# Two-layer cross-attention on eight cores: the second input's load on ScalarE's queue, and a new order of the steps

## The chip, the cores and the metric

The kernel runs on all eight cores of one Trainium2 chip, two of the sixteen batch entries on each, with no traffic between cores. The metric is the device time of the slowest core, in microseconds. The engines are TensorE (PE), VectorE (DVE), ScalarE (ACT), GpSimd (POOL) and SyncE (SP), which only issues transfers.

## The reference, cut to what matters

All in fp32. Layer 0 is an attention between channels' positions with a 16-wide key; layers 1 and 2 are the first two blocks of a transformer's cross-attention with 16 heads of 128, each with a bias key and value appended, followed by an MLP.

```
# layer 0, x1 = x, x2 = context, per batch entry [128, 256]
q = x1^T Wq^T + bq;  k = Wk x2 + bk;  v = Wv x2 + bv      # 16-wide q, k
x = v softmax(q k)^T + x1
# layers 1 and 2
h  = layer_norm(x)
qh, kh, vh = h wq + bq, context wk + bk, context wv + bv  # 16 heads of 128
kh, vh = kh with bias_k appended, vh with bias_v appended # 129 keys
x = x + softmax(qh kh^T / sqrt(128)) vh wo + bo
# MLP
x = x + gelu(layer_norm(x) w_fc1 + b_fc1) w_fc2 + b_fc2
```

## The kernel before

**Precision.** Most matmuls are made from two parts of each operand, a rounded `hi` and the remainder `lo`, in three passes hi·hi, hi·lo, lo·hi. ACT makes the hi parts (step `split_hi`, L630), DVE or POOL the lo parts (step `split_lo`, L294). The context's parts come from four PE transposes of `cin` (PE step `context`, L469), a copy by ACT (`context`, L633) and a subtraction by DVE (`context`, L725).

**Tiling.** The weights come in pieces of 128 x 1024 words (512 KB): `k`, `v`, `q` and `o`, 0 to 3 for the four groups of four heads in layer 1, 4 to 7 in layer 2, and `v 8`, `v 9` for the MLP. A ring of seven raw slots takes them. A load issued as the n-th waits until the lo part of the piece loaded seven before it is made. On PE, the grains `k j`, `v j`, `q j` are half a piece each (12 matmuls, or 6 wider ones): piece n gives grains 2n and 2n+1. They alternate between two PSUM banks, so each grain waits for the evacuation of the grain two before it (ACT for k, DVE for v and q). A unit (0 to 15) is one group of heads with one batch entry, taken through `scores`, `max` (DVE), `exps` (ACT), `recip` (DVE), `norm` (POOL), `transposes` (PE, copied by ACT), `values` (PE; DVE adds the bias), `ctx_hi` (ACT), `ctx_lo` (DVE) and `outputs` (PE).

**Order.** Each engine has a list written out by hand in `ORDER`, and runs it in that order. Semaphores make each step wait for what it needs. SP's list issues the transfers, and a wait in it holds all later ones: `keep_bias_v` (L338) waits for POOL's `bias_rows` step (L387); `row n` (L344) loads the value bias of group n and for n of 3 or more waits for an evacuation of v. On ACT's list the first step, `first_words`, is a load of 2 KB that nothing in the computation reads.

**The start.** PE runs 8 filler matmuls (`warm`, L463) until `cin` is in, then `context`, the layer-0 keys (L475, which need `l0w`), 4 fillers, the layer-0 queries (L482, which need `x`), layer-0 values, and scores for both entries (L495). Layer 0 runs on through DVE's `l0_max` (L742), ACT's `l0_exps` (L652), DVE's `l0_norm` (L749), PE's transposes (L507), ACT's copy (L658) and `l0_out` (L515), with the grains of the keys put between. DVE's `l0_out` adds to x, and `stats`, `rstd` (POOL), `xn` (DVE, L774), `norm_out` (PE transposes, L522; DVE scaling, L783), `norm_hi` (ACT, L675) and `norm_lo` (DVE) make the input of the queries. The same chain stands ahead of layer 2 and, without the parts, ahead of the MLP.

The two places of the code that the diff touches besides `ORDER`:

Of the kernel before, what the change touches and what calls it, by code (L numbers as in the profile page):

```python
# [58 lines left out]
def last_unit(n):  # L59
# [15 lines left out]
        l0_transposes 0, k 1, l0_transposes 1, l0_out 0, l0_out 1, k 2, k 3, norm_out 0 0, k 4, norm_out 0 1, k 5,  # L75
        q 0, q 1, q 2, scores 0, q 3, v 0, scores 1, v 1, transposes 0, scores 2, q 4, v 2, scores 3, values 0,
        transposes 1, v 3, q 5, k 6, scores 4, values 1, transposes 2, q 6, q 7, k 7, values 2, transposes 3, v 4,
        outputs 0, scores 5, values 3, v 5, scores 6, transposes 4, v 6, outputs 1, transposes 5, scores 7, values 4,
        v 7, outputs 2, transposes 6, values 5, outputs 3, k 8, values 6, transposes 7, outputs 4, outputs 5,
        values 7, v 8, outputs 6, v 9, outputs 7, k 9, k 10, k 11, norm_out 1 0, norm_out 1 1, k 12, k 13, q 8, q 9,  # L80
        q 10, q 11, scores 8, k 14, q 12, scores 9, transposes 8, q 13, values 8, scores 10, k 15, transposes 9,
        scores 11, q 14, q 15, values 9, transposes 10, v 10, v 11, v 12, scores 12, values 10, v 13, scores 13,
        transposes 11, outputs 8, outputs 9, scores 14, values 11, transposes 12, v 14, outputs 10, transposes 13,
        values 12, scores 15, v 15, values 13, transposes 14, outputs 11, transposes 15, values 14, outputs 12,
# [7 lines left out]
        split_hi q 3, ctx_hi 0, split_hi v 3, k 6, split_hi o 0, ctx_hi 1, transposes 2, split_hi k 4, split_hi o 1,
        k 7, exps 4, split_hi q 4, transposes 3, exps 5, ctx_hi 2, transposes 4, split_hi o 2, exps 6, split_hi v 4,
        ctx_hi 3, split_hi o 3, transposes 5, exps 7, transposes 6, ctx_hi 4, ctx_hi 5, split_hi q 5, transposes 7,
        k 8, split_hi k 5, ctx_hi 6, ctx_hi 7, split_hi k 6, split_hi v 5, k 9, k 10, k 11, split_hi k 7,
        norm_hi 1 0, norm_hi 1 1, k 12, split_hi v 6, k 13, split_hi q 6, exps 8, k 14, split_hi o 4, transposes 8,
        exps 9, split_hi q 7, exps 10, transposes 9, ctx_hi 8, k 15, exps 11, transposes 10, ctx_hi 9, split_hi v 7,
        exps 12, split_hi o 5, split_hi o 6, exps 13, transposes 11, ctx_hi 10, split_hi o 7, exps 14, transposes 12,
        ctx_hi 11, transposes 13, exps 15, ctx_hi 12, transposes 14, gelu_table, transposes 15, ctx_hi 13, ctx_hi 14,
        ctx_hi 15, split_hi v 8, gelu 0 0 0, gelu 0 0 1, gelu 0 1 0, split_hi v 9, gelu 0 1 1, gelu 1 0 0,  # L100
        gelu 1 0 1, gelu 1 1 0, gelu 1 1 1""",
    "vector": """
# [817 lines left out]
```

## Time and profile before

| what | us |
|---|---|
| median of 3 runs | 161.74 |
| lowest and highest run | 161.42, 163.34 |
| profiled execution, its own time | 161.06 |
| span of its slowest core (7), first to last instruction | 159.3 |
| spans of cores 0 to 6 | 158.4, 157.6, 158.5, 158.5, 158.5, 157.9, 159.0 |

The profile is of one execution, on its slowest core. The profiled execution's own time lies 1.8 us over its span: what comes before the first and after the last instruction. PE busy counts the time in which at least one matmul is under way.

### The profile page before, as it was taken

The numbers are of one execution on the slowest core, as the hardware profiler recorded it, in microseconds if no ns is written. First come the engines' busy times: TensorE is split into PE (matmuls) and PEld (weight loads), VectorE is DVE, ScalarE is ACT, GpSimd is POOL, SyncE is SP. The second block draws the span as 40 slices with busy tenths as digits, with TensorE's granted clock in tenths as the row PEclk, the third lists the DMA queues.
The fourth block names the chain that finished last, engine by engine and source line by source line (L and its number), as shares of the span: only waits on it lengthen the run. The fifth ranks groups of instructions, "written<-read, shape, count | busy, mean of one in ns | idle before, by whom it ended". The sixth has DMA issues, their size and how long they took to land.

```text
span 159.3 us, 3251 instructions; the slowest of 8 cores (157.6 to 159.3 us)
## 1 busy us (share of the span) xinstructions
PE 153.1 (96%) x1166; PEld 142.6 (90%) x1166; DVE 101.1 (63%) x199; ACT 96.6 (61%) x250; POOL 85.6 (54%) x70
## 2 busy tenths in 40 slices
PE   7988999999999999999999999999999999989993
PEld 2467799989999799999999999999899999989992
DVE  0087867536658498996556535485654597766891
ACT  3189577548639956956543833786469649433640
POOL 1046794385918962436199985842098633044610
PEclk9999999999999999999999999999999999999999
DMA  4999999931899048499907225797300002600001
GB/s 109 228 312 323 191 257 170 299 127 24 105 272 379 23 124 230 176 279 127 310 12 242 63 93 156 189 275 220 29 0 0 4 0 41 222 4 2 0 0 66
DMA packets 7647, 22.63 MB, mean 142 GB/s; under 512 B 960, under 2 KB 1984, under 8 KB 7504
## 3 DMA queue, kind: packets, MB, share of 16 engines
q1 hardware_dynamic: 7488, 22.43, 51.7%
q8 instruction: 9, 0.15, 0.4%
q14 instruction: 6, 0.05, 0.1%
q10 hardware_dynamic: 144, 0.00, 0.0%
HBM read 22.15 MB, written 0.28 MB: 141 GB/s over the span
## 4 chain that ended last, share of the span: by engine, by line
PE 78%; POOL 7%; ACT 5%; issue 3%; DMA 3%; DVE 2%; DVEq 0%; ACTq 0%; POOLq 0%
PE bank L282 51%; PE bank L540 8%; PE bank L564 7%; PE bank L595 4%; PE bank L551 4%; POOL wv_lo L294 3%; DMA cin<-ctx_in 3%; POOL prob L403 2%; POOL wk_lo L294 1%; ACT qT L652 1%; ACT wk_hi L630 1%; PE bank L522 1%; POOL x L399 1%; PE bank L515 1%; PE bank L469 1%
## 5 line engine op out<-in xcount | busy, mean ns | idle before, releaser
L403 POOL TENSOR_TENSOR prob<-prob,rinv 128x512 f32<-128x512 f32 x16 | 19.8, 1235 | 31.2 <-DVE rinv L825 31.2
L687 ACT ACTIVATE prob<-bank,nmax 128x129 f32<-128x129 f32 x64 | 22.6, 370 | 12.7 <-DVE nmax L818 11.5
L294 POOL TENSOR_TENSOR wv_lo<-raw,wv_hi 128x1024 fp32r<-128x1024 f32 x9 | 21.6, 2397 | 11.6 <-ACT wv_hi L630 11.5
L810 DVE TENSOR_TENSOR qT<-bank,params 128x512 f32<-128x512 f32 x16 | 11.0, 689 | 10.8 <-PE bank L282 6.2
L294 POOL TENSOR_TENSOR wk_lo<-raw,wk_hi 128x1024 fp32r<-128x1024 f32 (+1 forms) x6 | 12.1, 2026 | 9.2 <-ACT wk_hi L630 9.2
L564 PE MATMUL bank<-pT,v 128*128 128x128 f32 x128 | 16.9, 275 | 0.0
L540 PE MATMUL bank<-kT,qT 128*128 128x129 f32 x128 | 16.9, 274 | 0.0
L818 DVE TENSOR_REDUCE nmax<-bank 128x2 f32<-128x258 f32 x32 | 12.6, 418 | 6.0 <-PE bank L540 5.8
L540 PEld LDWEIGHTS bank<-kT,qT 128*128 128x128 f32 x128 | 15.9, 191 | 0.4
L564 PEld LDWEIGHTS bank<-pT,v 128*128 128x128 f32 x128 | 15.6, 191 | 0.1
L800 DVE TENSOR_TENSOR v<-bank,bv_less_bias_v_rows 128x512 f32<-128x512 f32 x16 | 11.0, 687 | 7.2 <-PE bank L282 7.1
L841 DVE TENSOR_TENSOR cTs_lo<-cT,cTs_hi 128x512 fp32r<-128x512 f32 x16 | 12.5, 786 | 4.7 <-ACT cTs_hi L701 4.7
L834 DVE TENSOR_TENSOR cT<-bank,params 128x512 f32<-128x512 f32 x16 | 11.0, 689 | 5.8 <-PE bank L564 5.7
L695 ACT ACTIVATE pT<-bank 128x512 f32<-128x512 f32 x16 | 9.5, 597 | 8.3 <-PE bank L551 8.2
L666 ACT ACTIVATE kT<-bank 128x512 f32<-128x512 f32 x16 | 9.5, 602 | 8.1 <-PE bank L282 8.1
L701 ACT ACTIVATE cTs_hi<-cT 128x512 fp32r<-128x512 f32 x16 | 10.1, 630 | 6.9 <-DVE cT L834 4.2
L630 ACT ACTIVATE wv_hi<-raw 128x1024 fp32r<-128x1024 f32 x10 | 10.6, 1060 | 4.5 <-DMA raw<-w_all 2.7
L687 ACT ACTIVATION_READ_ACCUMULATOR prob<-bank,nmax 128x1 f32 x64 | 13.2, 207 | 0.0
L294 POOL TENSOR_TENSOR wq_lo<-raw,wq_hi 128x1024 fp32r<-128x1024 f32 x4 | 10.3, 2574 | 4.4 <-ACT wq_hi L630 4.4
L282 PE MATMUL bank<-wv_hi,ctxT_hi 128*128 128x512 f32 x32 | 11.0, 424 | 0.0
L282 PE MATMUL bank<-ctxT_hi,wk_hi 128*128 128x256 f32 x64 | 10.8, 291 | 0.0
L282 PE MATMUL bank<-wo_hi,cTs_hi 128*128 128x256 f32 x64 | 10.6, 288 | 0.0
(104 smaller groups left out, 373.3 us busy)
## 6 DMA issues: line engine op xcount, KB each, us to landing
raw<-w_all SPq DMA_DIRECT2D x34, 512.0 KB, 7.3
bv_less_bias_v_rows<-bv_less_bias_v_dram SPq DMA_DIRECT2D x8, 256.0 KB, 8.5
v<-fc_in SPq DMA_DIRECT2D x1, 1024.0 KB, 5.9
bo_rows<-bo_all SPq DMA_DIRECT2D x1, 384.0 KB, 13.1
cin<-ctx_in SPq DMA_DIRECT2D x1, 256.0 KB, 4.1
x<-x_in SPq DMA_DIRECT2D x1, 256.0 KB, 4.8
out<-x SPq DMA_DIRECT2D x2, 128.0 KB, 1.7
l0w_sb<-l0w SPq DMA_DIRECT2D x1, 145.5 KB, 3.9
```

The lines of the kernel that those rows point to most:

```text
L282: mm = pe.matmul(out_ap, w[a], m[b], start=first and n == 0, stop=last, skip_group_check=True)
L294: eng.tensor_tensor(w_lo, src, w_hi.bitcast(f32), ALU.subtract).then_inc(lo_count((kind, n))[0], 1)
L403: pool.tensor_tensor(prob[:, u % 2, :, 0:P], prob[:, u % 2, :, 0:P], rinv[:, u % 2, :].unsqueeze(2).to_broadcast([P, HG, P]), ALU.mult).th ...
L540: mm = pe.matmul(score_ps[half][:, j * TS:(j + 1) * TS], QT[:, n % QUERIES, h, b * P:(b + 1) * P], KT[:, n % KEYS, h, b, :], start=True, s ...
L564: mm = pe.matmul(cT_ps[:, h * P:(h + 1) * P], V[:, n % VALUES, b, h * K:(h + 1) * K], pT[:, u % 2, h * P:(h + 1) * P], start=True, stop=True)
L630: act.activation(part(kind, n)[0], src, ACT.Identity).then_inc(split_hi, 1)
L687: last = act.activation(prob[:, u % 2, h, :], score_ps[half][:, j * TS:(j + 1) * TS], ACT.Exp, bias=nmax[:, u % 2, half, j:j + 1], accum_o ...
L800: dve.tensor_tensor(V[:, n % VALUES, b, :], bank_of(("v", j))[:, :], bvd[:, n % ROWS, :], ALU.add).then_inc(evac["v"], 1)
L810: dve.tensor_tensor(QT[:, n % QUERIES, 2 * half:2 * half + 2, :], bank_of(("q", j))[:, :].rearrange("p (h r) -> p h r", h=2), prm[:, at_co ...
L818: dve.tensor_reduce(nmax[:, u % 2, half, :], score_ps[half][:, 0:2 * TS].rearrange("p (j t) -> p j t", j=2), AX.X, ALU.max, negate=True).t ...
L834: dve.tensor_tensor(cT[:, u % 2, :].rearrange("p (h q) -> p h q", h=HG), cT_ps[:, :].rearrange("p (h q) -> p h q", h=HG), prm[:, at_col:at ...
L841: dve.tensor_tensor(cTs[1][:, u % 2, :], cT[:, u % 2, :], cTs[0][:, u % 2, :].bitcast(f32), ALU.subtract).then_inc(cT_split, 1)
```

## The change

The x load moves from SP's list, where it stood third, to ACT's list, right behind `first_words`; the issuing instruction is the same. SP's third transfer is now `load k 0`. ACT's and DVE's `context` steps move ahead of their layer-0 key and query steps. Beyond that all five lists are written anew, with the same steps in another order. The parts of them that matter here:

```diff
 "tensor"
-  k 2, k 3, norm_out 0 0, k 4, norm_out 0 1, k 5, q 0, q 1, q 2, scores 0, q 3, v 0, scores 1, v 1,
-  transposes 0, scores 2, q 4, v 2, scores 3, values 0, transposes 1, v 3, q 5, k 6, scores 4, values 1,
-  transposes 2, q 6, q 7, k 7, values 2, transposes 3, v 4,
+  k 2, k 3, k 4, norm_out 0 0, norm_out 0 1, k 5, q 0, q 1, q 2, scores 0, q 3, v 0, scores 1, v 1,
+  transposes 0, scores 2, q 4, values 0, v 2, scores 3, transposes 1, v 3, q 5, values 1, transposes 2,
+  k 6, scores 4, q 6, q 7, k 7, values 2, transposes 3, v 4,
 "scalar"
-  first_words, exp_table, l0_keys, l0_queries 0, context, l0_queries 1, split_hi first 0, split_hi first 1,
-  l0_exps 0, l0_values, split_hi k 1, l0_exps 1, split_hi k 2, l0_transposes 0, split_hi q 0, l0_transposes 1,
-  k 0, k 1, k 2, split_hi v 1, k 3, k 4, norm_hi 0 0, norm_hi 0 1, split_hi q 1, k 5, split_hi v 0,
-  split_hi q 2, exps 0, exps 1, transposes 0, split_hi k 3,
+  first_words, x, exp_table, context, l0_keys, l0_queries 0, l0_queries 1, split_hi first 0, split_hi first 1,
+  l0_exps 0, l0_values, l0_exps 1, split_hi k 1, l0_transposes 0, split_hi k 2, split_hi q 0, l0_transposes 1,
+  k 0, k 1, k 2, split_hi v 1, k 3, k 4, norm_hi 0 0, norm_hi 0 1, split_hi q 1, k 5, split_hi v 0,
+  split_hi k 3, split_hi q 2, exps 0, exps 1, transposes 0,
 "vector"
-  warm_tile, l0_keys, l0_queries 0, l0_queries 1, l0_max 0, context, l0_max 1, l0_norm 0, l0_norm 1,
-  split_lo k 2, split_lo k 1,
+  warm_tile, context, l0_keys, l0_queries 0, l0_queries 1, l0_max 0, l0_max 1, l0_norm 0, l0_norm 1,
+  split_lo k 1, split_lo k 2,
...
-  add 1 0, stats 2 0, values 15, ctx_lo 14, ctx_lo 15, xn 2 0, norm_out 2 0, add 1 1, stats 2 1, xn 2 1,
+  add 1 0, stats 2 0, values 15, ctx_lo 14, xn 2 0, ctx_lo 15, norm_out 2 0, add 1 1, stats 2 1, xn 2 1,
 "gpsimd"
-  split_lo first 0, split_lo first 1, bias_rows, split_lo q 0, key_column 0, rstd 0 0, rstd 0 1, scale_params,
-  split_lo v 1, key_column 1, split_lo v 0, norm 0, split_lo q 2, norm 1, key_column 2, key_column 3,
-  split_lo k 3, norm 2, split_lo v 2, split_lo v 3, residual_bias 0 0, norm 3, key_column 4, split_lo o 0,
+  split_lo first 0, split_lo first 1, bias_rows, split_lo q 0, rstd 0 0, rstd 0 1, scale_params, key_column 0,
+  split_lo v 1, key_column 1, key_column 2, split_lo v 0, norm 0, split_lo q 2, norm 1, split_lo k 3, norm 2,
+  key_column 3, split_lo v 2, residual_bias 0 0, key_column 4, residual_bias 0 1, norm 3, split_lo o 0,
+  split_lo v 3,
 "sync"
-  ctx, l0w, x, load k 0, load k 1, bias_rows, load k 2, load q 0, load v 0, load v 1, prm, keep_bias_v,
-  load q 1, load q 2, load q 3, row 1, load k 3, row 0, load o 1, bo, load v 2, row 3, load v 3, load o 0,
-  row 2, load k 4, load q 4, load o 2,
+  ctx, l0w, load k 0, load k 1, bias_rows, load k 2, load q 0, load v 0, keep_bias_v, prm, load v 1,
+  load q 1, load q 2, load k 3, load o 1, row 0, load v 3, row 1, load v 2, bo, load q 3, row 3, load o 0,
+  load k 4, row 2, load q 4, row 4, load o 2,
...
-                    if step == "x":
-                        sp.dma_start(x[:, :, :], x_in.rearrange("b p d -> p b d")).then_inc(in_loaded["x"], 16)
...
+                    if step == "x":
+                        act.dma_start(x[:, :, :], x_in.rearrange("b p d -> p b d")).then_inc(in_loaded["x"], 16)
```

## Rows read from the trace of the kernel before

**Rows 1.** The page's first part: busy us (share of the span), instructions.

```profile
...
PE 153.1 (96%) x1166; PEld 142.6 (90%) x1166; DVE 101.1 (63%) x199; ACT 96.6 (61%) x250; POOL 85.6 (54%) x70
...
```

**Rows 2.** PE's waits, core 7: us in total, times, longest.

```profile
...
PE bank L551 <- POOL prob L403: 0.2, 1, 0.2
...
```

**Rows 3.** Stretches, core 7: length, busy PE, PEld, DVE, ACT, POOL, clock, DMA.

```profile
...
40.00:60.00 20.00, 19.81 (x153) 18.63 (x153) 14.32 (x23) 14.30 (x38) 14.48 (x11) 1.00 0.66 183
...
140.00:150.00 10.00, 9.58 (x84) 9.38 (x83) 6.72 (x19) 4.75 (x11) 4.77 (x4) 1.00 0.01 2
...
```

**Rows 4.** Timeline, core 7, 0 to 24 us: start, busy us, instructions, idle before.

```profile
...
1.18 3.59 PE L463 MATMUL bank<-warm_tile 128*128 128x512 bf16 x8 [1.18 <-DVE warm_tile L720]
...
1.72 0.42 SPq L316 DMA_DIRECT2D x<-x_in  x1
...
4.93 1.08 PE L469 MATMUL bank<-ident,cin 128*128 128x128 f32 x4 [0.16 <-DMA cin<-ctx_in]
...
7.13 0.68 ACT L637 ACTIVATE wo_hi<-bank,l0w_sb 80x512 fp32r<-80x512 f32 x1 [4.44 <-PE bank L475]
...
7.80 1.03 PE L482 MATMUL bank<-x,l0w_sb 128*80 128x256 f32 x4
...
8.80 0.58 ACT L633 ACTIVATE ctxT_hi<-bank 128x512 fp32r<-128x512 f32 x1
...
9.28 0.47 ACT L642 ACTIVATE wo_hi<-bank,l0w_sb 80x256 fp32r<-80x256 f32 x1
...
9.55 0.48 PE L495 MATMUL bank<-wo_hi 80*128 80x256 f32 x2
...
10.29 0.69 DVE L742 TENSOR_REDUCE l_nmax<-bank 128x2 f32<-128x512 f32 x1
...
17.39 1.10 PE L515 MATMUL bank<-qT,l_vT 128*128 128x256 f32 x4 [0.33 <-ACT qT L658]
...
```

**Rows 5.** Timeline, core 7, around the first norm.

```profile
...
23.23 0.74 DVE L783 TENSOR_SCALAR bank<-bank,params 128x128 f32<-128x128 f32 x2 [0.42 <-PE bank L522]
...
24.01 0.39 ACT L675 ACTIVATE hT_hi<-bank 128x256 fp32r<-128x256 f32 x1
...
```

**Rows 6.** Timeline, core 7, 44 to 64 us.

```profile
...
47.25 1.06 ACT L630 ACTIVATE wv_hi<-raw 128x1024 fp32r<-128x1024 f32 x1 [2.44 <-DMA raw<-w_all]
...
```

**Rows 7.** Timeline, core 7, around the last norm.

```profile
...
138.95 0.55 POOL L393 TENSOR_TENSOR ln_rstd<-ln_mv,neg_half 128x1 f32<-128x1 f32 x1 [4.96 <-DVE ln_mv L770]
...
140.61 0.69 DVE L841 TENSOR_TENSOR cTs_lo<-cT,cTs_hi 128x512 fp32r<-128x512 f32 x1 [0.53 <-ACT cTs_hi L701]
...
141.22 0.41 DVE L774 TENSOR_SCALAR xn<-x,ln_mv,ln_rstd 128x256 f32<-128x256 f32 x1
...
141.68 0.44 PE L522 MATMUL bank<-ident,xn 128*128 128x128 f32 x2 [0.42 <-DVE xn L774]
...
```

**Rows 8.** The page's DMA issues (us to landing), and a wait of core 0's PE.

```profile
...
cin<-ctx_in SPq DMA_DIRECT2D x1, 256.0 KB, 4.1
x<-x_in SPq DMA_DIRECT2D x1, 256.0 KB, 4.8
...
PE bank L475 <- DMA l0w_sb<-l0w: 0.8, 1, 0.8
...
```

**Rows 9.** Timeline; landing of q 1 (core 7) and of one load on core 3; page.

```profile
...
12.83 1.74 POOL L387 TENSOR_TENSOR bv_less_bias_v<-prob 8x512 f32<-8x512 f32 x1
...
20.42 1.05 ACT L630 ACTIVATE wv_hi<-raw 128x1024 fp32r<-128x1024 f32 x1
...
30.14 0.37 ACT L687 ACTIVATE prob<-bank,nmax 128x129 f32<-128x129 f32 x1 [1.39 <-DVE nmax L818]
...
DMA to landing us min/median/max: 5.9/5.9/5.9
...
DMA to landing us min/median/max: 3.1/3.1/3.1
...
raw<-w_all SPq DMA_DIRECT2D x34, 512.0 KB, 7.3
...
```

More of the change, by code:

```diff
@@ L74 @@
         warm 8, context, l0_keys, warm 4, l0_queries 0, l0_queries 1, l0_values, l0_scores 0, l0_scores 1, k 0,
[L75 to L83, printed above, removed]
@@ L84 @@
-        values 12, scores 15, v 15, values 13, transposes 14, outputs 11, transposes 15, values 14, outputs 12,
+        l0_transposes 0, k 1, l0_transposes 1, l0_out 0, l0_out 1, k 2, k 3, k 4, norm_out 0 0, norm_out 0 1, k 5,
+        q 0, q 1, q 2, scores 0, q 3, v 0, scores 1, v 1, transposes 0, scores 2, q 4, values 0, v 2, scores 3,
+        transposes 1, v 3, q 5, values 1, transposes 2, k 6, scores 4, q 6, q 7, k 7, values 2, transposes 3, v 4,
+        outputs 0, scores 5, v 5, values 3, scores 6, v 6, transposes 4, outputs 1, v 7, transposes 5, scores 7,
@@ new lines @@
+        values 4, outputs 2, transposes 6, values 5, outputs 3, k 8, values 6, transposes 7, outputs 4, values 7,
+        outputs 5, k 9, outputs 6, outputs 7, v 8, k 10, k 11, v 9, norm_out 1 0, norm_out 1 1, k 12, k 13, q 8, q 9,
+        q 10, scores 8, q 11, k 14, scores 9, q 12, transposes 8, q 13, values 8, scores 10, k 15, transposes 9,
+        scores 11, q 14, transposes 10, q 15, values 9, v 10, v 11, values 10, v 12, scores 12, v 13, transposes 11,
+        scores 13, outputs 8, outputs 9, scores 14, values 11, transposes 12, v 14, outputs 10, transposes 13,
@@ L85 @@
+        values 12, scores 15, v 15, values 13, transposes 14, outputs 11, values 14, transposes 15, outputs 12,
         values 15, outputs 13, outputs 14, norm_out 2 0, outputs 15, fc1 0 0, fc1 0 1, norm_out 2 1, fc2 0 0 0,
@@ L92 @@
[L92 to L101, printed above, removed]
@@ L117 @@
[L117 to L124 removed]
+        split_hi k 3, split_hi q 2, exps 0, exps 1, transposes 0, exps 2, transposes 1, split_hi v 2, exps 3,
@@ new lines @@
+        split_hi q 3, transposes 2, split_hi v 3, k 6, split_hi o 0, split_hi k 4, ctx_hi 0, k 7, split_hi o 1,
+        exps 4, split_hi q 4, transposes 3, ctx_hi 1, exps 5, ctx_hi 2, split_hi o 2, exps 6, transposes 4,
+        split_hi v 4, ctx_hi 3, transposes 5, exps 7, split_hi o 3, transposes 6, ctx_hi 4, split_hi k 5, ctx_hi 5,
+        split_hi q 5, transposes 7, k 8, ctx_hi 6, split_hi v 5, ctx_hi 7, split_hi k 6, k 9, k 10, k 11,
+        split_hi k 7, norm_hi 1 0, norm_hi 1 1, k 12, split_hi v 6, k 13, split_hi q 6, split_hi o 4, exps 8, k 14,
@@ new lines @@
+        transposes 8, exps 9, split_hi q 7, exps 10, transposes 9, k 15, ctx_hi 8, exps 11, transposes 10,
+        split_hi v 7, ctx_hi 9, split_hi o 5, exps 12, split_hi o 6, exps 13, transposes 11, ctx_hi 10,
+        transposes 12, exps 14, split_hi o 7, ctx_hi 11, transposes 13, exps 15, ctx_hi 12, transposes 14,
+        gelu_table, ctx_hi 13, transposes 15, ctx_hi 14, ctx_hi 15, split_hi v 8, gelu 0 0 0, gelu 0 0 1, gelu 0 1 0,
+        split_hi v 9, gelu 0 1 1, gelu 1 0 0, gelu 1 0 1, gelu 1 1 0, gelu 1 1 1""",
```

41 lines of the change are left out of this document (20 added, 21 removed).

## The prediction, made before the changed kernel ran

> **What bounds the kernel now.** I read the page's totals first: TensorE (PE) is busy 153.1 of 159.3 us, and no other engine over 101.1 us [rows 1]. So at most 6.2 us of PE's idle time can be won, about 1.2 of it before the first matmul. The list of PE's waits then says whom it waited for: eight times in all, and after the first matmul never over 0.5 us, as the 0.2 for POOL's probabilities [rows 2]. The table of stretches gives the places: past 20 us three are not full, 40 to 60 (lacks 0.2), 140 to 150 (0.4) and the last, which holds the end [rows 3]. The kernel is bound by the order and the amount of PE's own work, and each edit is worth what it does to one of those short waits. The change removes no arithmetic and adds none.
>
> **The start, to the last layer-0 matmul.** PE begins with 8 filler matmuls to 4.77, waits 0.16 for the context `cin`, and makes the four transposes until 6.0 [rows 4]. ScalarE (ACT) sits idle until the layer-0 keys at 7.13, makes queries 0, only then the context's hi part (8.80), and queries 1 at 9.28 [rows 4]. In the new order context stands first: its input is there at 6.0, it fits into the idle time, and queries 1 run at 8.90, 0.4 earlier. VectorE (DVE) likewise makes the lo part near 6.6 instead of between the two maxima. What follows: VectorE ends queries 1 at 9.9 instead of 10.26, so l0_max 0 waits for PE's scores 0 (9.55 + 0.48) and starts at 10.06, not 10.29: 0.23 won. From the first exponential, right behind that maximum, to the second transposes' copy ACT runs without a gap, the same ten steps in both kernels, so l0_out 1, which waits for that copy on PE, comes at 17.1 and not 17.39 [rows 4]. PE's 0.4 us wait inside k 0 for the lo part goes too, but behind it stands the wait for the probabilities: it pays nothing by itself. **Won by l0_out 1: 0.23 us.**
>
> The x load costs ACT one issue (0.42 us on SP), ahead of the exponential's table. Before, ACT idled 4.44 us between the table's work and 7.13, so that ended at 2.7 [rows 4]; now it ends at 3.1, and the next ACT work comes at 6.0. Hidden by 2.9 us.
>
> **Given back at the first norm.** PE now runs k 4 ahead of norm_out 0 0, so both transposes stand together with only k 5 behind them. Before, the pair was split by k 4. Now the chain is: norm_out 0 0 (0.2), VectorE's scalings, 0.74 for each entry, norm_hi 0.39, with some 0.1 of handover, 2.2 us from the end of k 4. PE has norm_out twice (0.4) and k 5 (1.4) to cover it: 1.8. So q 0 waits 0.3 to 0.4, which is new [rows 5]. It eats the 0.23. **Net at q 0: between 0.1 won and 0.2 lost; I take 0.0.** The scaled parameters are ready earlier, which gains nothing, as the transposes are now the later ones.
>
> **The middle.** PE waited its 0.2 near 53 for unit 3's normalised probabilities [rows 2, 3], since GpSimd (POOL) took them behind the lo part of v 3, whose hi part on ACT had waited 2.44 for the DMA [rows 6]. That load was issued behind row 3, which waits for v 1's evacuation. Now v 3 is the eleventh load and goes out when the lo part of q 0 is done, about 20, and ACT has it long before 46; POOL also takes norm 3 ahead of lo o 0 and lo v 3. I followed units 0 to 4 through the new lists with these durations: norm 3 ends near 48.5, PE asks at 52.6. **Won: 0.19.** For the rest of layers 1 and 2 the lists differ by swaps of neighbours; PE showed no wait there and can gain none. I put 0, bounded by 0 and a loss of one wait like the 0.42 at the end [rows 7].
>
> **The end.** Before, PE idles 0.42 at 141.68 for `xn`, which VectorE makes at 141.22 behind ctx_lo 15, which waited 0.53 for ACT [rows 7]. Its own input, the inverse deviation, was made by POOL at 138.95, in 0.55. The new list has xn 2 0 ahead of ctx_lo 15: it runs at about 140.1 and is over at 140.5, before PE asks at 141.26, and before ctx_lo 15 could start (140.61). **Won: 0.42**, and the MLP behind it is a PE chain, so it arrives at the end whole.
>
> **Transfers at the start.** Before, `cin`, the layer-0 weights and x are one line in SP's queue (x third, issued at 1.72); x lands 4.8 us after its issue, at 6.5, and PE uses it at 7.80 [rows 4, 8]. An earlier x therefore gains nothing here. But x now starts about 1.2 in a second queue, beside `cin`. What that costs no row shows, as only one large transfer queue runs; bounds: 0, if `cin` keeps its lead of half a microsecond, and 0.8: `cin` landed at 4.8 and x at 6.5, with 401 KB between the two landings (x's 256 and the layer-0 weights' 145), so 180 KB that x pushes ahead of the rest of `cin` cost 0.8. Core 7's PE waits for `cin`; core 0 waited 0.8 for the layer-0 weights and still ended a microsecond before core 7 [rows 4, 8]. I take 0.2, nearer to the free end.
> By the Trainium skill ("DMA: Bandwidth & Descriptors", section "Issuing engines are not separate DMA queues") transfers issued from several engines interleave on the same engines and such a spread saves only issue time; by that rule x's bytes cost `cin` what they weigh, and the sum would lean to the 0.8 end; no row here, with one large queue, shows it.
>
> **Loads pushed back.** In SP's new list keep_bias_v stands ahead of prm and v 1. It waits until POOL has the bias difference, 12.83 + 1.74 = 14.57, so prm goes out near 14.7 and v 1 near 15.4, both some 9 us later than before. A load issued into an emptied queue lands in 3.1 to 5.9 us (one on core 3; q 1 on core 7) [rows 9]: v 1 at 18.5 to 21.3. ACT takes v 1's hi part at 20.42, ahead of the evacuation of k 3 that k 5 needs at 22.9 [rows 9]. With 1.05 and some 0.6 us for the two, v 1 may land as late as 21.2 and cost nothing. prm is wanted near 21 and is a small one. k piece 3, now split ahead of exps 0, follows three loads later, at the rate of the start (401 KB in 1.7 us) 6.5 us: 25.0 to 27.8. It is wanted at 26.8, and may be as late as 28.0, as it and q piece 2 (1.05 each) must be done before exps 0 at 30.14 [rows 9]. o 2 now waits for lo o 1 (by my walk 56.2), so it lands at 59.3 to 62.1, wanted 59.3; until 61.6 it fits ahead of the copy that transposes 5 need at 64.6. **0 each, with thin cover.**
>
> **Sum** on the profiled execution: 161.06 - 0.0 - 0.19 - 0.42 + 0.2 = 160.65, so -0.4. The profiled run lies 0.7 below the median of 161.74, so the forecast of the median is 161.3.
>
> **Rivals.**
> A. *Shared transfers.* The second queue takes the full 0.8 from `cin` or the layer-0 weights on the slowest core. -0.61 + 0.8 = +0.2: 161.9. For it: core 7's PE already waits for `cin`. Against: x is issued 0.5 later, and core 0 took a 0.8 wait without becoming the slowest. The Trainium skill's rule cited above would make this case here. Chance 0.2.
> B. *A late v 1 stops ACT.* (The slower side.) ACT's list is in order; with v 1 landing after 21.2 each microsecond delays k 3's evacuation, and PE stops at k 5. If it takes the 7.3 us of the median load [rows 9], it lands at 22.7 and the cost is 1.5: -0.4 + 1.5 = +1.1, 162.8. Chance 0.1; beyond 2%, some 3.2 us, only if the later loads shift as well: 0.03.
> C. *More is won.* If the chain before q 0 gives its 0.23 and k 4's shift costs nothing, and the fast cores' start is what counts (no loss on `cin`): -0.42 - 0.19 - 0.3 = -0.9, 160.8; with a little more from one of the waits in layer 0 that I counted as hidden (0.4 at k 0), 160.4. Chance 0.17.
> D. *It doesn't do what it says*: x's earlier landing has no reader. That is already in the forecast.
> The forecast has 0.53. PE can't gain 2%: that would be over half of all its idle time, most of which is at the two ends. Faster by over 2%: 0.02, slower: 0.04, within: 0.94; 2% is about what a measurement of this kernel tells from no change. The range goes from case C's 160.4, less 0.3 (the two lower runs of before lie that far apart), 160.1, to B's 162.8, rounded up to 162.9.
>
> **What the new profile would show.** ACT's ctxT_hi near 6.1 and PE's wait for ctxT_lo gone; l0_out 1 near 17.1; a new PE wait of 0.3 ahead of q 0 for norm_hi; no wait at transposes 3 and none for xn at the end; `cin`'s landing time, 4.1 before, at 4.1 to 4.6 (A: 5); the hi part of v 1 starting at 20.2 (B: after 21.3, released by a DMA). The forecast fails by a new PE wait of over 0.5 us in the middle, where I followed the lists only in part.

## The result, and the profile of the changed kernel

The changed kernel took 163.99 us (median of 6 runs, 163.61 to 165.27), the kernel before 162.05 in the same session (161.42 to 163.34): a ratio of 1.014 [1.0095, 1.0184], 1.9 us slower, where 161.3 was forecast and 162.9 was the upper end of the range. The profiled execution took 163.68. The ratios in this text leave out executions in which cores ran longer at a lower clock or that took over 1.5% more than the fastest, so that e8's ratio below rests on two of its 13 and its median (180.99) can't be read beside it, while e5 has no execution without a lowered clock.

The first view to read is that of the cores' spans:

```profile
core 0: 158.4 us, clock 1.000
core 1: 161.6 us, clock 1.000
core 2: 159.2 us, clock 1.000
core 3: 160.4 us, clock 1.000
core 4: 161.9 us, clock 0.989
core 5: 159.0 us, clock 1.000
core 6: 158.1 us, clock 1.000
core 7: 160.9 us, clock 1.000
```

Before, all eight lay between 157.6 and 159.3. Now four of them (0, 2, 5, 6) do as well as before and four are 1 to 3 us longer, and the slowest is the metric. Each pair of neighbours (0 and 1, 2 and 3, 4 and 5, 6 and 7) has one core of either kind. In all six executions the two spans of every pair lie 0.8 to 5.0 us apart, and which of the two is the late one changes. PE's waits on core 4 have the place; columns as in [rows 2]:

```profile
PE bank L473 <- DMA l0w_sb<-l0w: 2.1, 1, 2.1
...
PE bank L513 <- ACT qT L658: 0.7, 1, 0.7
PE bank L282 <- ACT hT_hi L675: 0.4, 1, 0.4
```

(PE's lines stand two lower than before: L473 is the layer-0 keys, L480 the queries.) The layer-0 weights come late. Here are the first transfers on core 4, by issue, size and us to landing, and then the same on core 6:

```profile
cin<-ctx_in SPq DMA_DIRECT2D x1, 256.0 KB, 3.3
x<-x_in ACTq DMA_DIRECT2D x1, 256.0 KB, 7.0
l0w_sb<-l0w SPq DMA_DIRECT2D x1, 145.5 KB, 5.6
```

```profile
cin<-ctx_in SPq DMA_DIRECT2D x1, 256.0 KB, 2.9
x<-x_in ACTq DMA_DIRECT2D x1, 256.0 KB, 4.3
l0w_sb<-l0w SPq DMA_DIRECT2D x1, 145.5 KB, 3.5
```

`cin` needs 2.9 to 3.4 us on the eight cores, against 4.1 on core 7 before [rows 8] (3.0 to 4.3 on all eight), so it isn't delayed. The weights need 5.5 to 5.9 on cores 1, 3, 4 and 7, on which PE waits 1.3, 1.7, 2.1 and 1.3 for them, and 3.2 to 3.7 on the other four, on which it doesn't wait (2.8 to 4.5 before). They are issued at 1.21, at the same moment as x on the other queue (1.20); `cin` went out 0.5 earlier. Now core 4's PE in the timeline, which answers to [rows 4]:

```profile
1.18 3.30 PE L461 MATMUL bank<-warm_tile 128*128 128x512 bf16 x8 [1.18 <-DVE warm_tile L720]
...
6.97 1.49 PE L473 MATMUL bank<-cin,l0w_sb 128*80 128x512 f32 x2 [2.06 <-DMA l0w_sb<-l0w]
8.26 1.91 PE L461 MATMUL bank<-warm_tile 128*128 128x512 bf16 x4
9.96 1.48 PE L480 MATMUL bank<-x,l0w_sb 128*80 128x256 f32 x4
11.28 0.94 PE L485 MATMUL bank<-l0w_sb,cin 128*128 128x128 f32 x7
...
19.80 1.10 PE L513 MATMUL bank<-qT,l_vT 128*128 128x256 f32 x4 [0.74 <-ACT qT L658]
...
27.34 0.71 PE L282 MATMUL bank<-hT_hi,wq_hi 128*128 128x256 f32 x4 [0.35 <-ACT hT_hi L675]
```

and core 6's, without the wait:

```profile
5.02 1.02 PE L473 MATMUL bank<-cin,l0w_sb 128*80 128x512 f32 x2
5.88 1.03 PE L461 MATMUL bank<-warm_tile 128*128 128x512 bf16 x4
6.74 1.03 PE L480 MATMUL bank<-x,l0w_sb 128*80 128x256 f32 x4
7.60 1.05 PE L485 MATMUL bank<-l0w_sb,cin 128*128 128x128 f32 x8
```

From the keys to the values (L485) core 6 needs 7.60 - 5.02 = 2.58 us, core 4 needs 11.28 - 6.97 = 4.31. The stretches of core 4 show its clock; columns as in [rows 3]:

```profile
7.00:8.00 1.00, 1.00 (x2) 0.28 (x3) 0.00 (x0) 0.00 (x0) 0.00 (x0) 0.73 0.70 257
8.00:9.00 1.00, 1.00 (x3) 0.30 (x2) 0.00 (x0) 0.50 (x1) 0.00 (x0) 0.50 1.03 344
9.00:10.00 1.00, 1.00 (x4) 0.45 (x3) 0.75 (x1) 0.18 (x1) 0.00 (x0) 0.50 0.94 344
10.00:11.00 1.00, 1.00 (x4) 0.66 (x3) 0.00 (x0) 0.00 (x0) 0.00 (x0) 0.56 1.03 328
```

After the idle 2 us the granted clock goes from 1.00 (2.4 GHz) down to 0.50 (1.2 GHz), and from 11 on it is 1.00 again. Core 4 so loses 1.95 at the keys (6.97 against 5.02) and 4.31 - 2.58 = 1.73 behind them, of the 3.72 by which its q 0 is later than core 6's 23.62.

Core 1 loses as much behind its wait, and its granted clock doesn't show it:

```profile
6.96 1.97 PE L473 MATMUL bank<-cin,l0w_sb 128*80 128x512 f32 x2 [1.33 <-DMA l0w_sb<-l0w]
8.72 1.73 PE L461 MATMUL bank<-warm_tile 128*128 128x512 bf16 x4
11.15 1.05 PE L485 MATMUL bank<-l0w_sb,cin 128*128 128x128 f32 x8
```

It needs 11.15 - 6.96 = 4.19 from the keys to the values, with a granted clock of 1.00 in every stretch from 6 to 11. Cores 3 and 7 need 2.62 behind waits of 1.69 and 1.27, and cores 2 and 5, which don't wait, 3.25 and 3.04. So the slow steps don't simply follow from a wait, and what made them slow on core 1 isn't shown.

The second thing to see is the rest, from q 0's first matmul to the end of the span. It takes 134.44 to 134.56 us on all eight cores of the changed kernel. Before it was 134.0 to 134.8, with the 0.42 for `xn` in it on every core [rows 7]. That wait is gone, and so is the one for the probabilities [rows 2], which only core 7 had; core 4 at the place of [rows 7]:

```profile
140.67 1.05 PE L562 MATMUL bank<-pT,v 128*128 128x128 f32 x8
141.48 0.72 PE L282 MATMUL bank<-wo_hi,cTs_hi 128*128 128x256 f32 x4
```

So 0.4 us was won on each core (0.6 on core 7) and yet the stretch isn't shorter: something else took it, and none of PE's listed waits names it.

### The profile page after: what moved, and what is told of

Same layout as the page of the kernel before. It is cut to its first block, busy times and chain, and to the rows that moved or that the text cites. A ratio compares the mean times of both kernels' runs of the same rounds, so it can differ in the third digit from the quotient of the medians.

```text
span 161.9 us, 3251 instructions; the slowest of 8 cores (158.1 to 161.9 us)
## 1 busy us (share of the span) xinstructions
PE 153.8 (95%) x1166; PEld 142.6 (88%) x1166; DVE 101.7 (63%) x198; ACT 97.2 (60%) x250; POOL 89.2 (55%) x71
## 4 chain that ended last, share of the span: by engine, by line
PE 88%; ACT 4%; DMA 3%; DVE 1%; issue 1%; SPq 0%
PE bank L282 57%; PE bank L562 9%; PE bank L538 9%; PE bank L593 4%; PE bank L549 4%; DMA l0w_sb<-l0w 3%; ACT qT L652 1%; ACT wk_hi L630 1%; PE bank L461 1%; PE bank L473 1%; PE bank L480 1%; PE bank L520 1%; PE bank L513 1%; DVE bank L783 1%; ACT qT L658 1%
## 5 line engine op out<-in xcount | busy, mean ns | idle before, releaser
L401 POOL TENSOR_TENSOR prob<-prob,rinv 128x512 f32<-128x512 f32 x16 | 18.8, 1174 | 30.7 <-DVE rinv L825 30.7
L294 POOL TENSOR_TENSOR wv_lo<-raw,wv_hi 128x1024 fp32r<-128x1024 f32 x9 | 22.5, 2499 | 7.4 <-ACT wv_hi L630 7.4
L294 POOL TENSOR_TENSOR wk_lo<-raw,wk_hi 128x1024 fp32r<-128x1024 f32 (+1 forms) x6 | 12.1, 2024 | 12.8 <-ACT wk_hi L630 12.8
L841 DVE TENSOR_TENSOR cTs_lo<-cT,cTs_hi 128x512 fp32r<-128x512 f32 x16 | 16.1, 1004 | 4.6 <-ACT cTs_hi L701 4.5
L294 POOL TENSOR_TENSOR wq_lo<-raw,wq_hi 128x1024 fp32r<-128x1024 f32 x5 | 12.8, 2569 | 4.1 <-ACT wq_hi L630 4.1
L282 PE MATMUL bank<-hT_hi,wq_hi 128*128 128x256 f32 x64 | 11.0, 293 | 0.4 <-ACT hT_hi L675 0.4
```

The costliest lines, as they stand in the source:

```text
L282: mm = pe.matmul(out_ap, w[a], m[b], start=first and n == 0, stop=last, skip_group_check=True)
L294: eng.tensor_tensor(w_lo, src, w_hi.bitcast(f32), ALU.subtract).then_inc(lo_count((kind, n))[0], 1)
L401: pool.tensor_tensor(prob[:, u % 2, :, 0:P], prob[:, u % 2, :, 0:P], rinv[:, u % 2, :].unsqueeze(2).to_broadcast([P, HG, P]), ALU.mult).th ...
L841: dve.tensor_tensor(cTs[1][:, u % 2, :], cT[:, u % 2, :], cTs[0][:, u % 2, :].bitcast(f32), ALU.subtract).then_inc(cT_split, 1)
```

## Experiments

The first five ask about the start, e6 and e5 about TensorE's list, e7, e8 and e11 about the start and the end without the rest, and the others about what the lists cost behind q 0. "Stretch" is the time from q 0 to the end of the span.

**e1: the changed kernel with x third on SP's queue again.**

```
"scalar"  first_words, [x,] exp_table, context, l0_keys, ...      # x taken out
"sync"    ctx, l0w, x, load k 0, load k 1, ...                    # x put in
```

> The changed kernel with the x load put back third on SP's list, all else kept. Theory 1 (x in ACT's queue delays the layer-0 weights on some cores): no core's PE waits for l0w by more than 0.8 us, l0w lands in 3.3 to 4.5 us as before, and the slowest core falls by 1.5 to 3 us: 161.3 to 162.3 in time. What is left above or below the kernel before is the new order's: about 0 to +0.4. Theory 2 (the new lists are slower in themselves, l0w's wait is an accident of the profiled execution): time stays within 0.7 of 164.0.

Measured: 161.79 us, ratio 1.0014 [0.9982, 1.0046]. The weights land after 2.8 to 3.9 us on all cores and nobody waits for them. Three cores wait 1.3 to 1.9 for x instead, a fourth 0.3. The whole loss that could be measured goes with x's queue; what is left is a kernel like the one before, in which the forecast gain is still missing. Its stretch is 134.4 to 135.0: as in the changed kernel.

**e2: the kernel before with x on ACT's queue, nothing else.**

```
"scalar"  first_words, x, exp_table, l0_keys, ...
"sync"    ctx, l0w, load k 0, load k 1, ...
```

> The kernel before with only the x load moved to ACT's list behind first_words. Theory 1: it is slower than before by 1.5 to 2.5 us, with waits of 1 to 2 us for l0w on some cores. Theory 2: within 0.5 of before.

Measured: 163.06, ratio 1.0054 [1.0017, 1.0092]. PE waits 1.1 to 1.4 for the weights on cores 0, 2, 4 and 6, and here are core 4's transfers:

```profile
x<-x_in ACTq DMA_DIRECT2D x1, 256.0 KB, 6.4
l0w_sb<-l0w SPq DMA_DIRECT2D x1, 145.5 KB, 5.5
```

Core 7's PE waits 1.3 for x. The move alone makes the weights late, again on one core of each pair, though not on the same ones, and the kernel slower. But it costs 0.5%, where 1.5 to 2.5 us had been expected and the changed kernel loses 1.3% against e1; the intervals just overlap, and why it is less isn't shown.

**e3: the kernel before with x fourth on SP, behind load k 0.**

```
"sync"    ctx, l0w, load k 0, x, load k 1, ...
```

> The kernel before with x fourth on SP's list, behind load k 0: a large weight load directly behind l0w, no second queue. Theory 1 (the second queue takes l0w's share): l0w lands in 3.3 to 4.5 us as before; x lands later, about 9 us, and PE waits for it by some 2 us at the layer-0 queries on every core, evenly. Theory 3 (k 0 behind l0w is what delays it, as transfers of one queue overlap): l0w lands at 5.5 us on some cores here too.

Measured: 164.13, ratio 1.0136 [1.0079, 1.0192]. The weights need 3.3 to 3.8 us everywhere, and each core waits 0.7 to 3.1 for x. A 512 KB load right behind the weights doesn't delay them, so the changed kernel's k 0 in that place isn't the cause: it takes x in the other queue. It also shows why x can't simply go later.

**e4: the changed kernel with x behind the exponential's table on ACT.**

```
"scalar"  first_words, exp_table, x, context, ...
```

> The changed kernel with the x load behind the exponential's table on ACT's list, so issued at about 2.7 instead of 1.2. Theory 1 in the form that l0w and x, issued in the same hundredth of a microsecond on two queues, share: l0w lands early (3.3 to 4.5 us) on all cores, x at about 8, PE waits up to 1 us for x on each core; time 162 to 163.5. If the delay comes from any second queue or from k 0 it stays: waits for l0w of over 1 us on some cores.

Measured: 163.58, ratio 1.0097 [1.0059, 1.0135]. The weights need 5.4, 6.3, 6.0 and 7.0 on cores 1, 2, 4 and 7 (PE waits 1.1, 2.0, 1.7, 2.7), 3.8 to 4.5 on the others. But x didn't go out later. On all eight cores its issue stands at 1.25 or 1.26, against 1.20 in the changed kernel; core 4:

```profile
1.22 0.47 SPq L314 DMA_DIRECT2D l0w_sb<-l0w  x1
1.25 0.42 ACTq L617 DMA_DIRECT2D x<-x_in  x1
```

The table's load starts at 1.19 and doesn't hold the issue behind it. So this run repeats the changed kernel, with the same result, late weights on one core of each pair, and says nothing on what a later issue of x would do.

**e12: the changed kernel with the layer-0 weights ahead of the context.**

```
"sync"    l0w, ctx, load k 0, load k 1, ...
```

> The changed kernel (x on ACT's queue) with l0w and ctx exchanged on SP's list. Theory 1 (x beside SP's line draws whichever transfer stands second there into the slow stretch on some cores): l0w lands in under 4 us everywhere, cin on some cores at 5 us and more after its issue, PE then waits 1 to 2 us at the context's transposes; time 163.5 to 165. Theory 3 (the late one is l0w itself, by its 1164-byte rows): l0w stays late on some cores even though it is issued first, cin lands within 3.5.

Measured: 165.68, ratio 1.0229 [1.0182, 1.0276]. Now the weights land after 2.3 to 3.1 us and PE waits 0.3 to 3.9 for `cin`. Core 7:

```profile
cin<-ctx_in SPq DMA_DIRECT2D x1, 256.0 KB, 7.4
l0w_sb<-l0w SPq DMA_DIRECT2D x1, 145.5 KB, 3.1
```

What stands first in SP's line isn't delayed, what stands second is. In both orders the second is also the one issued beside x (here `cin` at 1.16 and x at 1.17), 0.4 to 0.5 behind the first, and no run here separates the place in the line from the moment of the issue. The Trainium skill ("DMA: Bandwidth & Descriptors", section "Issuing engines are not separate DMA queues") says that transfers started by several engines interleave on the same engines. The traces agree in that x delays a transfer of the other queue (the weights at 5.6 on core 4 instead of 3.5 on core 6 of the changed kernel).

**e6: e1 with norm_out 0 0 ahead of k 4 again.**

```
"tensor"  ... k 2, k 3, norm_out 0 0, k 4, norm_out 0 1, k 5, q 0
```

> e1 with norm_out 0 0 put back ahead of k 4 on TensorE's list. If the 0.35 to 0.4 us wait for norm_hi at q 0 comes from that swap, it is gone, with at most one more alternation (0.1), so the span from l0_out 1 to q 0 falls by 0.2 to 0.4. Else it stays.

Measured: 161.86, ratio 0.9998 [0.9963, 1.0033]. The wait of 0.2 to 0.4 for `hT_hi`, there on all but one core of e1, is gone on all of them, and from the second l0_out to q 0 six cores take 7.1, where all of e1's took 7.5. The stretch behind q 0 is 134.45 to 135.2, no shorter.

**e5: e1 with the PE list of before from q 0 on, the other lists new.**

```
"tensor"  ... k 5, q 0, q 1, ...     # from here on as in the kernel before
```

> The changed kernel with x on SP (e1) and TensorE's list of the kernel before from q 0 on; the other engines' lists stay new. Theory 1: a change between plain blocks (scores, values, transposes) and split blocks (projections, outputs) costs TensorE about 0.08 us each way, and the new list has 31 pairs of them against 25 of the old one. From the start of q 0 to the span's end e1 takes 134.4 to 134.6 us; this one should take 0.5 to 0.9 less, less what waits (of which the trace will show some) come with the mixed lists. Theory 2: the extra time after q 0 is in waits that the lists bring, not in the alternation: it stays at 134.4 or grows.

Measured: 181.81, ratio 1.1219 [1.1162, 1.1275]. PE then stops for evacuations (2.4 us for v's, 1.4 for q's, 1.2 for the context's), the stretch is 143 on core 0, and one die's clock is 0.87 (in each of the eight executions at least four cores have one below 0.89). It says nothing on the cause, but how closely the five lists hang together.

**e7: the kernel before with the edits of the start and the end alone.** ACT and DVE make the context's parts first, l0_exps 1 is ahead of split_hi k 1, DVE's lo parts of k 1 and k 2 change places, and xn 2 0 is ahead of ctx_lo 15; x stays on SP, PE's, POOL's and SP's lists stay.

```
"scalar"  first_words, exp_table, context, l0_keys, l0_queries 0, l0_queries 1, ..., l0_exps 1, split_hi k 1,
          l0_transposes 0, split_hi k 2, ...
"vector"  warm_tile, context, l0_keys, ..., split_lo k 1, split_lo k 2, ..., ctx_lo 14, xn 2 0, ctx_lo 15
```

> The kernel before with two parts of the change alone: the context's parts first on ScalarE and VectorE (with l0_exps 1 ahead of split_hi k 1, and the lo parts of k 1 and k 2 in the new order), and xn 2 0 ahead of ctx_lo 15. By the prediction's steps it wins 0.2 at l0_out 1 and 0.42 at the last norm: ratio 0.994 to 0.998. The rival, that transfers at the start decide and hide this: within 0.2% of before, with the two waits gone in the trace all the same.

Measured: 160.75, ratio 0.9919 [0.9883, 0.9956]. This beats both kernels. Its stretch is 133.35 to 133.7, 1.0 shorter than that of e1. The new lists therefore cost a microsecond behind q 0 that these edits don't.

**e8: e7 with SP waiting for x before load k 1.**

```
"sync"    ctx, l0w, x, load k 0, x_in, load k 1, ...
          if step == "x_in": sp.wait_ge(in_loaded["x"], 16)
```

> e7 with SP waiting for x to land before it issues load k 1 and all later loads. Theory 1 (the weight loads of all cores slow the input transfers on some cores): x lands in 4.4 to 5.3 us on all cores, no waits of over a microsecond for x, and the slowest core falls by 0.3 to 1 us against e7. Theory 2 (the slow period has another source, or k 0 alone is enough): x still lands at 6 to 7 us on some cores, and the loads pushed back cost 0 to 1 us.

Measured: ratio 0.9987 [0.9924, 1.005], from two executions. x lands after 4.2 to 4.7 us on seven cores, as hoped. PE then waits 0.7 to 2.8 at the second l0_out for ACT's copy, which stands in ACT's list behind the hi parts of the pieces whose loads were held: on the five cores on which this wait is over 0.7, ACT itself waits 0.3 to 2.0 for those loads. No gain over e7 shows, though two executions say little.

**e11: e7 without the 2 KB load of `first_words`** (nothing in the computation reads it) and without SP's wait for it at the end.

```
"scalar"  exp_table, context, ...
```

> e7 without the 2 KB load of the first words on ScalarE's queue, so SP's queue is alone at the start. If any second queue disturbs the input transfers, l0w and x land earlier or more evenly and the time falls by 0.3 to 1 us. If the small load serves to open the way for the first weights (or does nothing), the time stays or rises, with k 0 landing later.

Measured: 160.92, ratio 0.9943 [0.9906, 0.9981]. The weights land after 2.8 to 3.1 us on all cores (2.7 to 4.0 in e7), x after 4.4 to 6.5, and the time is about that of e7: no gain that shows.

**e9 and e10: does changing between plain and split matmuls cost?** In the timeline, the first four matmuls of a split step take 0.55 to the next start behind a plain step and 0.47 otherwise, and the new PE list has 32 plain blocks between split ones behind q 0 where the old one has 26. (Split are the three-pass steps, plain the single-pass ones such as scores, values and transposes.) e9 adds one plain transpose behind each of twelve split grains, e10 the same number inside plain blocks, both on e7.

```
EXTRA = {("v", 0), ("q", 5), ...}                      # e9; e10: {("values", 0), ("values", 1), ...}
if grain in EXTRA: pe.transpose(bank_ps[:, 0:P], ident[:, :], ident[:, :])
```

> e7 with 12 extra transposes of the identity on TensorE (128 x 128, plain fp32), each ahead of a projection grain that follows another split block, into the bank that the grain then overwrites; the outputs stay the reference's. Theory 1 (alternation costs TensorE time): each extra costs its own 0.11 us and one pair of changes, 0.16 more: +3.2 us from q 0 to the end against e7 (133.5), so about 136.8. Theory 2 (an alternation costs nothing, the new list's time is in small waits): +1.3 us, 134.8, like e10.

> e7 with the same 12 extra transposes, each ahead of a values or transposes step that follows another plain block, into that step's bank. Both theories: +1.3 us from q 0 to the end (12 x 0.11), about 134.8. The difference e9 - e10 is what 12 pairs of changes cost: 1.9 by theory 1, 0 by theory 2.

Measured: 162.18, ratio 1.003 [1.0001, 1.0059], and 162.39, ratio 1.0022 [0.9991, 1.0052]. On the cores without another wait the stretch is 134.7 to 134.9 in e9 and 134.9 to 135.3 in e10. The change costs nothing here.

**e13 and e14: the same with eight transposes each**, as blocks of the kernel have four or eight matmuls.

```
for _ in range(8): pe.transpose(...)
```

> The kernel of e7 with eight extra plain fp32 transposes after each of twelve split grains that are followed by another split grain, so each block is between two split ones. Read is the time from q 0 to the end of the span, 133.5 us in e7. Twelve blocks of eight at 0.81 us each are 9.7. Theory 1 (a change between a plain and a split block costs 0.08 us each way, for blocks of the kernel's size): 12 x 0.16 = 1.9 more, 145.1. Theory 2 (changes cost nothing, as the single matmuls of e9 and e10 had it): as e14, about 143.2 to 144.1.

> The kernel of e7 with the same twelve blocks of eight plain transposes put inside plain blocks (ahead of values and transposes steps), so that no change between plain and split is added. Theory 1: q 0 to the end 133.5 + 12 x 0.81 to 0.88 = 143.2 to 144.1, and 1.5 or more below e13. Theory 2: the same time as e13, within 0.3.

Measured: a stretch of 143.9 to 144.1 on all eight cores of both (171.13 and 170.69 us in one run each). For blocks of this size that settles it. A block of e13 in the timeline of core 6:

```profile
30.79 1.04 PE L427 MATMUL bank<-ident 128*128 128x128 f32 x8
31.58 0.71 PE L284 MATMUL bank<-wv_hi,ctxT_hi 128*128 128x512 f32 x2
32.13 0.63 PE L284 MATMUL bank<-wv_hi,ctxT_lo 128*128 128x512 f32 x2
```

and one of e14, core 1:

```profile
39.84 1.04 PE L570 MATMUL bank<-ident 128*128 128x128 f32 x8
40.71 1.06 PE L572 MATMUL bank<-pT,v 128*128 128x128 f32 x8
```

Between plain steps the eight take 40.71 - 39.84 = 0.87. Between split ones they take 31.58 - 30.79 = 0.79, and the pass behind them 0.55 instead of 0.47: 0.87 again. The 0.08 belongs to the plain block, whose end lies a little inside the next step. It was never a price of changing.

**e16: e1 with three plain blocks fewer between split ones in layer 2.**

```
"tensor"
-  scores 8, q 11, k 14, scores 9, q 12, transposes 8, ... q 14, transposes 10, q 15, values 9, v 10, v 11,
-  values 10, v 12, scores 12, v 13
+  scores 8, q 11, k 14, q 12, scores 9, transposes 8, ... q 14, q 15, transposes 10, values 9, v 10, v 11,
+  v 12, values 10, scores 12, v 13
```

> The kernel of e1 with TensorE's list of layer 2 changed in two places: q 12 ahead of scores 9, and q 15, v 12 moved so that transposes 10 and values 9 stand together and values 10 and scores 12 too. Plain blocks between split ones fall by three, the other lists stay. Theory 1 (0.16 us for each plain block between split ones): from the second norm to the last 54.1 - 0.5 = 53.6 us. Theory 2 (changes cost nothing, what counts are short delays by other engines): 54.1 or more, as no engine's list follows the new order.

Measured: 162.15, ratio 1.0033 [0.9994, 1.0071]. From the second norm to the last it takes 54.4 us, more than e1's 54.1. Again the count doesn't decide.

With the stretch cut at the two norms, its loss gets places. From q 0 to the second norm's transposes e7 takes 62.6 us on all cores and the changed kernel 62.85 to 62.96 (0.3 more), and from there to the last norm's 53.31 and 54.08 to 54.12 (0.8 more); the MLP takes 17.5 to 17.7 in both. The last part of layer 2, from transposes 13 on, is the same steps in both but for one swap, and takes 140.57 - 127.78 = 12.79 in e7 and 140.61 - 127.17 = 13.44 in the changed kernel (core 6): 0.65 of the 0.8. This is that place in the changed kernel, with all engines but only the lines that matter:

```profile
127.46 1.06 ACT L630 ACTIVATE wo_hi<-raw 128x1024 fp32r<-128x1024 f32 x1
...
128.55 1.23 DVE L294 TENSOR_TENSOR wo_lo<-raw,wo_hi 128x1024 fp32r<-128x1024 f32 x1 [1.05 <-ACT wo_hi L630]
...
130.36 0.68 DVE L834 TENSOR_TENSOR cT<-bank,params 128x512 f32<-128x512 f32 x1
130.44 0.63 PE L282 MATMUL bank<-wv_lo,ctxT_hi 128*128 128x512 f32 x2
...
131.19 1.13 PE L562 MATMUL bank<-pT,v 128*128 128x128 f32 x8
```

PE's pass at 130.44 is followed by the next start after 0.75, where 0.47 is usual: 0.28 lost. DVE's evacuation of values 12 ends 0.15 before values 13 begins, and it was late because DVE had stood idle for 1.05 until ACT had the hi part of o 7.

**e15: e1 with values 12 ahead of ctx_lo 11 on DVE.**

```
"vector"  ... recip 14, values 12, ctx_lo 11, max 15, ...        # was: recip 14, ctx_lo 11, values 12, max 15
```

> The kernel of e1 with VectorE's values 12 ahead of ctx_lo 11, as in the kernel before. In e1 TensorE's values 13 starts 0.27 us after the matmul before it, right behind VectorE's evacuation of values 12. Theory 1 (that evacuation holds values 13): from the second norm to the last 53.8 us instead of 54.1, and the whole 0.3 us faster than e1: about 161.5. Rival (the gap is TensorE's own, or the time goes into the next wait): 54.1, as e1.

Measured: 162.21, ratio 1.0014 [0.9974, 1.0053]. The gap ahead of values 13 is gone, but values 14 now wait 0.7 for ACT's copy (core 6), and from the second norm to the last it takes 54.6. The delay was real, and it was only handed on.

**e17: e1 with the ends of PE's, ACT's and DVE's lists as before** (from outputs 8, exps 13 and max 14 on; xn 2 0 stays early).

```
"scalar"  ... transposes 11, ctx_hi 10, split_hi o 7, exps 14, transposes 12, ...
"vector"  ... split_lo o 7, values 12, recip 14, max 15, ctx_lo 11, recip 15, values 13, v 15, ...
"tensor"  ... outputs 11, transposes 15, values 14, ...
```

> The kernel of e1 with the ends of TensorE's, ScalarE's and VectorE's lists (from outputs 8, exps 13 and max 14 on) as in the kernel before, xn 2 0 alone staying ahead of ctx_lo 15. Theory 1 (the loss of layer 2 sits in this stretch): from the second norm to the last 54.1 - 0.65 = 53.45 us, and the whole 0.6 us faster than e1, about 161.2. Rival (it comes from the layer's earlier steps, and the stretch only shows it): 54.1 as in e1.

Measured: 162.36, ratio 1.0026 [0.9995, 1.0058], 54.5 from norm to norm. From transposes 13 on it takes 12.8, as in e7, so that place is healed. But ahead of it PE now has a new wait:

```profile
128.74 0.63 PE L551 MATMUL bank<-ident,prob 128*128 128x128 f32 x4 [0.92 <-ACT pT L695]
```

ACT makes transposes 12's copy behind exps 14 in this order, at 127.98, and transposes 13 waits for it. The whole tail put back brought a wait that the changed kernel doesn't have.

**e18: e1 with ACT's split_hi o 7 ahead of transposes 12 and exps 14, one step moved.**

```
"scalar"
-  ctx_hi 10, transposes 12, exps 14, split_hi o 7, ctx_hi 11
+  ctx_hi 10, split_hi o 7, transposes 12, exps 14, ctx_hi 11
```

> The kernel of e1 with one step moved: ScalarE's split_hi o 7 ahead of transposes 12 and exps 14, as in the kernel before. Theory 1 (this step's late place holds VectorE's lo part of o 7, and through it values 12's evacuation and TensorE's values 13): from the second norm to the last 53.5 to 53.8 us. Rival (VectorE's own order of ctx_lo 11, values 12 and max 15 is what costs): 54.1, with the late lo part gone and the gap of 0.27 ahead of values 13 still there.

Measured: 161.85, ratio 1.0001 [0.9968, 1.0035]; 53.59 to 53.64 from norm to norm on all eight cores, 0.5 less than e1. Core 0 at the same place:

```profile
122.81 1.06 ACT L630 ACTIVATE wo_hi<-raw 128x1024 fp32r<-128x1024 f32 x1 [0.30 <-PE bank L282]
...
127.88 1.21 DVE L294 TENSOR_TENSOR wo_lo<-raw,wo_hi 128x1024 fp32r<-128x1024 f32 x1
...
129.68 0.68 DVE L834 TENSOR_TENSOR cT<-bank,params 128x512 f32<-128x512 f32 x1
...
130.91 0.63 PE L282 MATMUL bank<-wv_lo,ctxT_hi 128*128 128x512 f32 x2
131.37 1.05 PE L564 MATMUL bank<-pT,v 128*128 128x128 f32 x8
```

Counted from the second norm, ACT makes the hi part 5.1 us earlier, ahead of exps 14, DVE no longer idles in front of the lo part and makes it 1.1 us earlier, and PE's pass is followed after 0.46. Values 13 and 14, which took 0.97 and 1.00 to the next start in the changed kernel, take 0.89 each. So 0.5 of the 0.8 in layer 2 is shown to come from this one step. The median, over eight cores with their uneven starts, is too coarse to show it against e1 (161.79); the equal figure on all eight cores does.

## Why the prediction was wrong, step by step

*The start.* Right. `ctxT_hi` is made at 4.95 on core 4, behind an earlier `cin`, and PE's wait for the lo part is gone. What came next stood as said: the chain through ACT, for which PE waits 0.7 at the second l0_out (0.33 before, [rows 4]). The 0.23 was there too: from the layer-0 values to that l0_out it takes 8.50 to 8.52 on seven cores, where it took 8.72 to 8.74 on seven before (core 7 takes 9.42, as its first piece of k came late).

*x's issue on ACT hidden.* Right: ACT is through with the table at 3.2 and idles 1.72 until the context.

*Given back at the first norm.* Right in place and size: 0.35 for `hT_hi`, where 0.3 to 0.4 was expected, and e6 shows that k 4's place makes it. From PE's second l0_out to q 0 core 4 takes 27.34 - 19.80 = 7.54, core 7 before 24.54 - 17.39 = 7.15, the 0.4 that was reckoned.

*Transfers at the start.* This step failed. I took 0.2 for x in a second queue and bounded it at 0.8, working it out for `cin`, which was first in line and even landed earlier. The one hit was the second in line, issued beside x, the weights: 5.5 to 5.9 us instead of 3.2 to 3.7, a wait of 1.3 to 2.1, and then 1.6 and 1.7 us more on cores 1 and 4, on which PE's next steps ran slowly, with the clock halved on core 4 alone. Rival A had the mechanism and named the weights too, but its price, 0.8, came from counting bytes ahead of a single reader. The other part of the error is how I went from a core to the metric. I argued that core 0 took a 0.8 wait and still ended early. With one core of each pair hit, four out of eight, in every execution, one of those hit nearly always ends last. Against e1 the mean of the cores' spans rose by 0.6 us (159.9 from 159.3), the slowest core's span by 2.3 (162.5 from 160.2). Shown by e1 against the changed kernel (1.0014 and 1.014: x's queue is 1.3%, some 2 us) and by e12; e2 shows it with 0.5%. I had put x's start beside `cin`; it went out beside the weights.

*The middle, first part.* The wait for unit 3's probabilities is gone, as forecast, but only core 7 of the profiled execution had it. Of the 0.19 nothing was to be won on the others: with the old middle, e7 takes 62.6 us from q 0 to the second norm on its cores and has no such wait. I had read PE's waits on one core.

*The middle, "the rest of the lists".* This step failed too. I put 0, bounded by a loss of 0.42, because PE had shown no wait there and only neighbours were swapped. It cost 1.1: 0.3 in layer 1 and 0.8 in layer 2. Of the latter e18 shows 0.5 as the late hi part of o 7: a step at the tail of ACT's list for that unit, on which DVE waits and behind DVE two of PE's evacuations. I had looked for waits of PE, and this came as a row of delays of 0.1 to 0.3, none of which the list of waits names. I had also bounded it by one wait, when the lists have dozens of places.

*The end.* Right: xn is ready, 0.42 won. e7 is the proof of both ends: the wait gone and the norm-to-norm time at 53.31 against 53.89 before, a little more than was reckoned.

*Loads pushed back.* Right for PE: it waits for none of v 1, k 3 or o 2 on any core, so rival B didn't come. ACT did wait, 0.67 for v 1 and 0.23 for k 3 on core 7 and 0.5 to 2.6 for o 2 on all eight; the thin cover held. Rival C's "more is won" holds for e7's start and end alone, 0.8% faster than before.

The sum by the parts as measured: ahead of q 0, 0.2 won and 0.4 lost; behind it, 0.6 won (at the last norm, by e7) and 1.1 lost; and 1.3% or some 2.0 us lost through x's queue. That is +2.7 by the parts against a measured +1.9 by the medians and +2.3 by the ratio (the interval reaches from 1.5 to 3.0). For e1, which has all but x's queue, the parts give +0.7, and it measured +0.2 (-0.3 to +0.7).

*What stays open.* The 0.3 us of layer 1 and 0.3 of layer 2's 0.8 have no cause shown. The first is there on every core of every kernel with the new lists (e1, e6, e15 to e18) and not in e7; the second is what e18 still has, 53.6 against 53.31. What makes one core of each pair get its transfer late is open as well; that it is one of each pair suggests something the two share, but no run tried it. So is whether x would still cost if it were issued well behind the weights. And that the halved clock follows from the wait was seen on core 4 but not tried: in e7, with x on SP, core 0 waits 1.41 for ACT's hi part at 9.7 to 11.1 and has a granted clock of 0.50 from 12 to 18, while core 3 of the changed kernel waits 1.69 and keeps 1.00.

## What to carry to other kernels

A transfer moved to another engine's queue isn't made independent; it can delay the line it left, and here the bill went to the transfer that stood second there and went out at the same moment. Price it for each transfer that has a reader waiting, and by the slowest of the cores and not the typical one. Read waits on all cores before putting a price on one. And look in the trace whether a moved issue really moved: in e4 it didn't. In lists ordered by hand, a stretch without waits is no stretch in which swaps are free: measure it from one fixed point to another on all cores, where 0.1 us shows, and follow each step that was moved later to the engine behind it. If the time moves less than the known waits that were removed, the cause is in small delays between starts, and a single step put back, as in e18, finds it better than a whole list put back, as in e5 or e17.

## What the runs showed of the hardware

With one large queue the second transfer landed within 2.8 to 3.9 us on all cores (e1; 2.8 to 4.5 in the kernel before). With x in a second queue it took 3.2 to 7.0 (changed kernel and e4), in two groups with a gap between them, one core of each pair of neighbours in either group. An issue of x placed behind the activation table's load in ACT's list went out at 1.25 all the same, while that load ran from 1.19 to 2.47 (e4, core 4). A PE idle for 2.06 us at 5 to 7 us into the kernel was then granted 0.50 of its clock for about three microseconds, with a filler matmul group at 1.91 instead of 1.03 us; on another core the same group took 1.73 with 1.00 granted. And a block of plain fp32 matmuls costs the same between split ones as between plain ones, 0.87 us for eight, though the timeline books 0.08 of it under the step that follows.
